# Another order for the first two patch embeddings, the turned biases and the class norm, and the pack of biases on ScalarE's DMA queue

### Which function is being tuned?

```python
# x: 16 images 128x128x3, patches of 16x16 -> (16, 64, 768); W: (768, 192)
h = patchify(x, 16) @ W + b                        # (16, 64, 192)
h = concat([broadcast(cls_tok), h], axis=1)        # (16, 65, 192)
n = layernorm(h)
q, k, v = n @ Wq + bq, n @ Wk + bk, n @ Wv + bv    # 12 heads of 16
a = softmax(causal(q @ k.T) / 4) @ v
h = h + a @ Wo + bo
h = h + soft_moe(layernorm(h))                     # 8 experts, 4 slots each, 24 hidden units
```

### What was edited?

The load of `pa` moves from SyncE's queue (third there) to ScalarE's (third there, behind `xt_first`). TensorE's `turn_biases` goes from ahead of `embedding(1)` to behind it. On VectorE `cls_statistics` goes behind `norm1_statistics(0)`, and `cls_norm` behind `norm1(0)`. On GpSimd the power of pair 0's norm goes ahead of that of the class token's. No instruction is added or removed.

```diff
@@ sync
             for i, part in enumerate(PC_PARTS):
                 sp.dma_start(wt[:, part, :], wtok[:, part, :]).then_inc(in_wt[i], 16)
-
-            sp.dma_start(pa[:, :], pack_a).then_inc(in_a, 16)
             sp.dma_start(xt_next[:, :, :], xt[1]).then_inc(in_next, 16)
             sp.dma_start(pb[0:DC, :], pack_b).then_inc(in_b, 16)
@@ gpsimd
+            norm1_power(0)
             power(c_rstd[:, 1:2], c_rstd[:, 0:1], powers[:, 0:1], cls_step, CLS["var_eps"])
-            norm1_power(0)
             norm1_power(1)
@@ tensor
             embedding(0, t_ps, True)
+            embedding(1, o_ps)
             pe.wait_ge(const_a, IDENT)
             turn_biases()
-            embedding(1, o_ps)
             turn_norm1(0, t_ps)
@@ vector
             dve.wait_ge(in_a, 16)
+            norm1_statistics(0, t_ps)
             cls_statistics()
-            norm1_statistics(0, t_ps)
+            norm1(0)
             cls_norm()
-            norm1(0)
             norm1_statistics(1, o_ps)
@@ scalar
             for i, part in enumerate(PC_PARTS):
                 act.dma_start(xt_first[:, part, :], xt[0, :, part, :]).then_inc(in_first[i], 16)
+            act.dma_start(pa[:, :], pack_a).then_inc(in_a, 16)
```

### What did one profiled run look like?

The page is one execution under the profiler, slowest core; times in us unless marked ns, Lnnn a source line. Parts: engine busy times, 40 slices in busy tenths (PEclk is TensorE's granted clock), DMA queues, the critical chain, the costliest instruction groups (busy, mean ns, idle before and its releaser), DMA issues.

```text
span 101.6 us, 3308 instructions
## 1 busy us (share of the span) xinstructions
PE 94.8 (93%) x1240; PEld 81.3 (80%) x1240; DVE 76.4 (75%) x279; ACT 53.7 (53%) x171; POOL 35.0 (34%) x75
## 2 busy tenths in 40 slices
PE   5899989998899999999999999999989799799991
PEld 3498877996797889989889998989877489488750
DVE  5626617959988898897878889887998886787441
ACT  3202360750368348465935855594681759668630
POOL 5714389017323704442280345146122003900000
PEclk9999999999999999999999999999999999999999
DMA  2999810023005000400040040000000000000044
GB/s 57 340 343 279 273 44 6 0 37 127 0 0 141 20 0 3 155 10 0 15 147 0 3 134 27 0 0 6 0 0 6 3 0 6 0 3 0 0 171 149
DMA packets 2608, 6.37 MB, mean 63 GB/s; under 512 B 304, under 2 KB 1088, under 8 KB 2592
## 3 DMA queue, kind: packets, MB, share of 16 engines
q1 hardware_dynamic: 2272, 5.76, 17.8%
q10 hardware_dynamic: 320, 0.41, 1.1%
HBM read 5.36 MB, written 0.80 MB: 61 GB/s over the span
## 4 chain that ended last, share of the span: by engine, by line
PE 72%; DVE 8%; issue 7%; POOL 4%; DMA 4%; ACT 3%; POOLq 0%; DVEq 0%; ACTq 0%
PE t_ps L560 13%; PE k_ps L574 6%; PE k_ps L472 5%; PE s_ps L619 5%; PE s_ps L607 4%; PE o_ps L472 4%; PE q_ps L472 4%; DMA xt_first<-xt 4%; PE o_ps L632 3%; PE o_ps L467 3%; PE s_ps L593 2%; PE o_ps L560 2%; POOL ln_s L385 2%; DVE s_max L1012 2%; PE w_ps L472 2%
## 5 line engine op out<-in xcount | busy, mean ns | idle before, releaser
L385 POOL TENSOR_TENSOR ln_s<-ln_s,powers 128x2 f32<-128x2 f32 x8 | 5.7, 714 | 27.6 <-DVE ln_s L938 27.6
L560 PE MATMUL t_ps<-wt,xt_next 128*128 128x192 f32 x72 | 12.7, 326 | 0.0
L560 PEld LDWEIGHTS t_ps<-wt,xt_next 128*128 128x128 f32 x72 | 11.6, 190 | 0.0
L1347 ACT ACTIVATE probs<-s_sub 128x260 f32<-128x260 f32 (+1 forms) x17 | 8.5, 509 | 3.4 <-DVE s_sub L1018 3.2
L385 POOL TENSOR_TENSOR ln_rstd<-ln_rstd,powers 128x1 f32<-128x1 f32 x8 | 4.5, 560 | 14.2 <-DVE ln_rstd L1054 14.2
L1018 DVE TENSOR_TENSOR s_sub<-s_ps,s_max 128x260 f32<-128x260 f32 (+1 forms) x17 | 8.7, 530 | 0.1
L1012 DVE TENSOR_REDUCE s_max<-s_ps 128x12 f32<-128x780 f32 x8 | 7.7, 967 | 0.7 <-PE s_ps L607 0.7
L1360 ACT ACTIVATE probs_t<-s_ps 128x512 f32<-128x512 f32 (+2 forms) x14 | 6.9, 493 | 1.1 <-PE s_ps L619 1.0
L574 PE MATMUL k_ps<-pb,ln_t 96*64 96x96 f32 x128 | 7.0, 252 | 0.4 <-ACT k_heads L1337 0.4
L619 PE MATMUL s_ps<-ident,probs 128*128 128x128 f32 x48 | 6.9, 278 | 0.4 <-ACT probs L1347 0.4
L574 PEld LDWEIGHTS k_ps<-pb,ln_t 96*64 96x64 f32 x128 | 5.5, 136 | 1.9 <-issue 1.3
(11 more groups left out here) (275 smaller groups left out, 237.7 us busy)
## 6 DMA issues: line engine op xcount, KB each, us to landing
xt_next<-xt SPq DMA_DIRECT2D x7, 384.0 KB, 3.1
pc<-pack_c SPq DMA_DIRECT2D x1, 769.0 KB, 8.5
wt<-wtok SPq DMA_DIRECT2D x2, 288.0 KB, 4.2
pb<-pack_b SPq DMA_DIRECT2D x1, 432.0 KB, 7.6
xt_first<-xt ACTq DMA_DIRECT2D x2, 192.0 KB, 4.4
out_tok<-h_all SPq DMA_DIRECT2D x1, 384.0 KB, 4.0
out_tok<-h_all SPq DMA_DIRECT2D x2, 192.0 KB, 2.0
pa<-pack_a SPq DMA_DIRECT2D x1, 194.5 KB, 4.8
```

The lines of the kernel that those rows point to most:

```text
L385: pool.tensor_tensor(dst, src, exponents, ALU.pow).then_inc(step, 1)
L560: last = mm(bank[:, 0:D], x[:, c, :], wt[:, c, :], start=c == 0, stop=c == PC - 1)
L1347: act.activation(probs[p % 2][:, r].rearrange("p r m j -> p (r m j)"), s_sub[:, r].rearrange("p r h j -> p (r h j)"), ACT.Exp, scale=SM_SC ...
```

### How long did it take before?

| | before |
|---|---|
| time, median of 3 | 103.47 us (103.38, 103.47, 104.97) |
| profiled execution: own time, span | 103.47 us, 101.6 us |
| busy PE (TensorE), share of the span | 94.8 us, 93% |
| busy DVE (VectorE) | 76.4 us, 75% |
| busy ACT (ScalarE) | 53.7 us, 53% |
| busy POOL (GpSimd) | 35.0 us, 34% |
| granted TensorE clock | full (9 in every slice) |
| chain that ended last, PE / DVE / POOL / DMA / ACT | 72% / 8% / 4% / 4% / 3% |

### Faster or slower?

Change in run time: +1.3%.

| | before | after |
|---|---|---|
| time, median of 6 runs each | 103.44 us | 105.06 us |
| ratio of the times, 95% interval | | 1.0131 (1.0087 to 1.0175) |
| profiled execution: own time, span | 103.47 us, 101.6 us | 104.62 us, 102.8 us |
| busy PE | 94.8 us, 93% | 94.5 us, 92% |
| chain that ended last: PE, DMA | 72%, 4% | 66%, 7% |

The kernel became slower by 1.3%, about 1.35 us. (The ratio and its interval leave out the executions that ran over 1.5% above the fastest of the same kernel, so the ratio is a little smaller than that of the medians, which stand 1.62 us apart.)

What follows compares the result with a forecast made beforehand. The prediction took the first 12 us to be bound by TensorE behind the first loads. It summed 103.47 + 0.25 (bias copies) + 0.1 (loads) to about 103.8 us, range 103.1 to 104.6.

Steps and rivals of the forecast that it cites:

- the late bias copies: ScalarE before the first queries: bias copies, starting near 10.55 us, hold up the turned norm's copy, delaying queries 0.25 to 0.3 us.
- The loads together are worth +0.1 us: First loads: embedding 0 perhaps delayed some tenths, up to 0.2 us perhaps regained ahead of embedding 1; together +0.1 us.
- The norm of pair 0 is written at 10.31 us: VectorE and GpSimd reordering gains nothing: norm written by 10.31 us, while embedding 1 held TensorE until 10.50.
- TensorE does the same work: TensorE at the start: 0.33 us of bias transposes go behind embedding 1; turned norm still reached at about 10.5 us.
- A shift here comes out nearly whole at the end: First 12 us: TensorE stays on 72% of the chain to the end, so a shift should arrive nearly whole.
- The strongest way to the other side: Start: both embeddings sooner with one less pack ahead on SyncE's queue, bias copies absorbed; half a microsecond saved, 103.0 us.

### Why the prediction missed

The forecast was 103.8 us (103.1 to 104.6), a little slower and within 2% of before. Measured were 105.06 us, ratio 1.0131 (1.0087 to 1.0175). The direction was right, but its main reason, the late bias copies, turned out not to count in this kernel, so that it was right by luck; the size was a third of a microsecond where it is about 1.35, and the time lay outside the range.

**Main cause.** The load of `pa`, moved to ScalarE's queue, lands about 2 us later: 7.0 us from issue to landing instead of 4.8. Pair 0's patch bias is in it, so in the profiles the work on pair 0's norm begins at 8.72 us instead of 8.02. That puts 0.71 us on the first queries, and it comes through to the end. In two kernels with the new orders and without the bias transposes, which differ only in the queue of this load, the time was 1.0020 times that of the kernel before (0.9987 to 1.0054) with `pa` on SyncE's queue and 1.0149 (1.0085 to 1.0212) with it on ScalarE's. With only this load moved and all orders as they were, it was 1.0104 (1.0051 to 1.0157). When SyncE held back its further loads until `pa` had landed, `pa` was there after 4.93 us from the same place on ScalarE's queue. It is late because it shares the 16 DMA engines with `xt_next` and the packs behind it, which used to be behind it on the same queue.

**The rest.** Of the 1.08 us by which the last step is later in the profiles, 0.37 came in behind the first queries. About 0.3 of them go with the new orders of VectorE and GpSimd, 0.25 as one pause of VectorE at about 25 us: from the first queries to the last step the two profiled kernels with the old orders took 87.96 and 88.08 us, the six with the new ones 88.30 to 88.45. The profiled executions differ by 1.15 us, so the 0.2 us up to the ratio's 1.35 stand in no profile.

Point by point:

- *The loads together are worth +0.1 us: `pa` may delay the second part of the weights by some tenths, `xt_next` comes a little earlier.* This is the step that failed. It priced what the moved load does to the others and put the load's own landing at nothing. The others did gain (embedding 0 was over at 7.18 us instead of 7.98, embedding 1 began at 7.62 instead of 8.28), to no use, since the norm waited for `pa`. The landing alone is worth 0.71 us at the first queries.
- *The norm of pair 0 is written at 10.31 us, while embedding 1 holds TensorE until 10.50, so nothing is to be had from the orders of VectorE and GpSimd.* The reading was too kind to the norm. In the kernel before TensorE's weight load for turning it began at 10.36, having waited 0.15 us for it: there was no slack, and 0.71 us of lateness at the norm became 0.71 us at the first queries. After the change the norm was written at 11.02 us, and TensorE stood idle for 0.90 us ahead of turning it. Nor were the orders free behind the start, where they go with 0.3 us; with the old place of the transposes and of the load that doesn't show in the time, 1.0012 (0.9971 to 1.0052).
- *The bias copies, now late, hold up the copy of the turned norm by 0.25 to 0.3 us.* The mechanism exists, but not in the change as it stands: the copies were done at 10.74 us, the norm's copy came at 11.53. Without the transposes the change was as slow as with them, 1.0149 (1.0085 to 1.0212). With `pa` put back on SyncE's queue the biases did count: 1.0071 (1.0035 to 1.0108) with them, 1.0020 (0.9987 to 1.0054) without. That is about 0.5 us, twice the forecast; the intervals of the two runs overlap a little.
- *TensorE does the same work, so the 0.33 us of transposes can go behind embedding 1 at no price.* Missed, and it is why the term above is larger. Embedding 1 was waiting for `xt_next` already before the change (its first weight load waited 0.21 us behind those of the transposes), so the transposes had filled idle time. With `pa` early and the biases behind, TensorE stood idle for 1.33 us ahead of embedding 1 and then did the transposes on the path: 0.33 us of them and about 0.2 us of waiting for the bias copies. (About 0.4 of the 1.33 us are a later landing of `xt_next` in that profile, with the same loads.)
- *A shift here comes out nearly whole at the end.* Right: 0.71 us at the first queries, 0.70 at 24 us, 1.08 at the last step, 0.37 us being added on the way.
- *The strongest way to the other side: both embeddings sooner, 103.0 us.* The embeddings were sooner and the time wasn't, for the reason in the first point.

The late load and the late biases lie side by side ahead of the same step, the copied norm of pair 0, and the later one counts. The ratios alone (load alone 1.0%, orders alone 0.7%, both 1.3%) are too wide to show that the two don't add; the rows are (copies done at 10.74, norm copied from 11.53), and so is the change without the transposes, which was no faster.

The Trainium skill, DMA: Bandwidth & Descriptors, section Issuing engines are not separate DMA queues, says that loads started by different engines run on the same 16 DMA engines and interleave. The trace agrees, with 82 packets of one queue and 75 of the other between 6 and 7 us. The same page of the Trainium skill, section Queues, rings and completion order, says that a DMA engine goes round-robin between the queues that have work, by packets; no run here shows the turns themselves. Had the forecast started from that, a load with nothing large behind it on its queue would have been seen to compete with all that SyncE issues after it.

### What carries over to other kernels?

- Where a load is moved to another queue, estimate its own landing first. Here `pa` ahead of `xt_next` on one queue landed after 4.8 us, and beside it from the other queue after 7.0. In a case like this the transfer that the next step needs belongs ahead of the large ones on the same queue; whether the size of the others' packets matters was not tried.
- Small work that TensorE does while it would wait for a load is free, and loses that once it is moved (here 0.33 us of transposes and the copies behind them, about 0.5 us). Ask of each neighbour what it waits for before moving it "behind" the other.
- An expected gain (here, embeddings 0.8 us sooner) counts only if every input of the next step comes sooner, too.

### What did the runs show of the hardware?

- **The speed of the first matmuls differs from run to run, and the row of the granted clock doesn't show it.**
```profile
L560 PE MATMUL t_ps<-wt,xt_first x12: 326/334/661, 4.9 to 7.7; 128*128 128x192 f32 x12
```

  (duration in ns: least, median, most.) In the kernel with only the new orders of VectorE and GpSimd the same twelve records read:

```profile
L559 PE MATMUL t_ps<-wt,xt_first x12: 527/527/659, 5.2 to 8.9; 128*128 128x192 f32 x12
```

  Embedding 0 took 3.05 us in the one and 4.18 in the other, and 2.32 to 4.18 over the eight profiles, with the same instructions of TensorE ahead of it. The execution with 4.18 took 105.35 us, where the median of that kernel is 103.81. So this is most likely a part of the spread between runs where embedding 0 is on the path. After the change it isn't, and its runs spread as well (103.98 to 106.78 us over sixteen); there the landing of `pa` is the likelier part: it came 6.77 to 7.40 us after the issue in the three profiles with `pa` on ScalarE's queue and SyncE's loads beside it. Neither is shown beyond these profiles. Single profiles of such a kernel are to be compared by what released each step, and times only over several runs. The Trainium skill, TensorE: Matmul & The Clock Gate, Part 1, says that the number of slow matmuls at a kernel's start varies from run to run. The traces agree in that.
- **A new pause on VectorE.** Ahead of pair 2's norm, at about 25 us, VectorE waited 0.28 us for nothing that the profile shows. Kernel after:

```profile
24.77 0.22 DVE L936 SCALAR_TENSOR_TENSOR c_s<-var_scale,c_mv,var_shift 128x2 f32<-128x2 f32 x1
25.28 0.38 DVE L1057 TENSOR_SCALAR ln<-h_all,ln_mv,ln_rstd 128x192 f32<-128x192 f32 x1 [0.28 <-issue]
```

  Kernel before:

```profile
24.07 0.22 DVE L938 SCALAR_TENSOR_TENSOR c_s<-var_scale,c_mv,var_shift 128x2 f32<-128x2 f32 x1
24.21 0.38 DVE L1059 TENSOR_SCALAR ln<-h_all,ln_mv,ln_rstd 128x192 f32<-128x192 f32 x1
```

  It stands in all six profiles with the new orders of VectorE and GpSimd and in neither of the two with the old ones (before, and the load alone), and makes the step from 0.70 to 0.96 us in the shift: the first step behind it, `p_sum`, began 0.97 us later than before. Its cause stays open, and so does which of the two orders brings it; a load of instructions (q8, one packet) passes 0.5 to 0.6 us after the start of `c_s` in all eight profiles, with the pause and without, so its mere presence doesn't explain it. The run with only these two orders changed, 1.0012 (0.9971 to 1.0052), neither shows a loss of a quarter of a microsecond nor rules it out.
